# Combine weights from the slot-major logits, token maxima taken ahead of the exponential

## What was changed

Only the slot-major logits are computed, into four banks. ScalarE copies each unit to `comb` in SBUF, and the units' maxima and exponentials read that copy. VectorE takes the maximum over the 8 experts by four `tensor_tensor` maxima; TensorE transposes the result, VectorE reduces it to one maximum for each token, TensorE spreads that over the partitions, and VectorE adds its negative to all of `comb`. ScalarE's exponential then gives the combine weights in place, already with the slots on the partitions, so the transposes in the experts' loop are gone. GpSimd adds up the experts' weights, and TensorE sums over the slots by matmuls with a column of ones.

```diff
             def slot_logits(n):
...
-                        last = nc.tensor.matmul(halves(bank(S0 + u % 2))[:, i, :], l, r, start=m == 0,
+                        last = nc.tensor.matmul(logit_bank(n)[:, i, :], l, r, start=m == 0,
...
-            slot_logits(0)
-            slot_logits(1)
-            pe_logit(pe, "logit00")
-            slot_logits(2)
+            for n in range(PAIRS):
+                slot_logits(n)
             pe.wait_ge(g_lo, lo_of("kp1"))
             pe_unit_transposes(pe, U_SLOT)
-            pe_logit(pe, "logit10")
-            slot_logits(3)
             pe_unit_transposes(pe, U_SLOT + 1)
-            pe_logit(pe, "logit01")
             pe_slot_product(pe, 0)
             pe_unit_transposes(pe, U_SLOT + 2)
-            pe_logit(pe, "logit11")
+            pe_token_max(pe)
             pe_slot_product(pe, 1)
+            pe_token_spread(pe)
             pe_unit_transposes(pe, U_SLOT + 3)
+
+        def pe_token_max(pe):
+            pe.wait_ge(comb_max, 4)
+            for t in range(NT):
+                last = nc.tensor.transpose(halves(bank(Y))[:, 0, t * P:t * P + P], comb_b[:, 0, t * P:t * P + P], ident[:, :])
+            last.then_inc(token_T, 1)
+
+        def pe_token_spread(pe):
+            pe.wait_ge(cmax_ready, 1)
+            for t in range(NT):
+                last = nc.tensor.matmul(halves(bank(Y))[:, 1, t * P:t * P + P], comb_stat[:, 0, t:t + 1].to_broadcast([P, P]),
+                                        ident[:, :], start=True, stop=True)
+            last.then_inc(cbc_ready, 1)
...
             for e in range(E):
                 if e + 1 < E:
                     hidden(e + 1)
-                comb_transpose(e)
                 output(e)
                 if e > 0:
                     combine(e - 1)
+                if e == 2:
+                    pe_token_sums(pe)
...
+            logit_copy(0)
+            logit_copy(1)
             act_unit_exp(act, U_SLOT)
+            logit_copy(2)
             act_unit_exp(act, U_SLOT + 1)
-            act_hi(act, "logit00")
+            logit_copy(3)
             act_unit_hi(act, U_SLOT)
             act_unit_exp(act, U_SLOT + 2)
-            act_hi(act, "logit10")
             act_unit_hi(act, U_SLOT + 1)
             act_unit_exp(act, U_SLOT + 3)
-            act_hi(act, "logit01")
             act_slots(act, 0)
             act_unit_hi(act, U_SLOT + 2)
-            act_hi(act, "logit11")
             act_slots(act, 1)
             act_unit_hi(act, U_SLOT + 3)
-            for half in range(2):
-                act_w2_hi(act, 0, half)
-
-            for t in range(NT):
-                act.wait_ge(cmax_ready, t + 1)
-                nc.scalar.activation(comb[:, t, :], logit[:, t, :], ACT.Exp, bias=comb_stat[:, 0, t:t + 1],
-                                     accum_out=comb_stat[:, 1, t:t + 1]).then_inc(cexp_ready, 1)
+            act_w2_hi(act, 0, 0)
+            for j in range(PAIRS):
+                act.wait_ge(cshifted, j + 1)
+                nc.scalar.activation(comb[:, 2 * j:2 * j + 2, :], comb[:, 2 * j:2 * j + 2, :], ACT.Exp).then_inc(cexp_ready, 1)
+            act_w2_hi(act, 0, 1)
...
             dve_unit_max(dve, U_SLOT)
             dve_unit_max(dve, U_SLOT + 1)
+            dve_task_lo(dve, "kp2")
             dve_unit_inv(dve, U_SLOT)
-            dve_task_lo(dve, "kp2")
+            dve_unit_max(dve, U_SLOT + 2)
             dve_unit_inv(dve, U_SLOT + 1)
-            dve_unit_max(dve, U_SLOT + 2)
+            largest(comb_a[:, :, :], comb[:, 0:2, :], comb[:, 2:4, :])
+            dve_unit_max(dve, U_SLOT + 3)
             dve_unit_lo(dve, U_SLOT)
             dve_unit_inv(dve, U_SLOT + 2)
-            dve_unit_max(dve, U_SLOT + 3)
+            dve_task_lo(dve, "kp3")
+            largest(comb_b[:, :, :], comb[:, 4:6, :], comb[:, 6:8, :])
+            dve.wait_ge(comb_max, 2)
+            largest(comb_a[:, :, :], comb_a[:, :, :], comb_b[:, :, :])
+            dve_unit_inv(dve, U_SLOT + 3)
+            dve.wait_ge(comb_max, 3)
+            largest(comb_b[:, 0, :], comb_a[:, 0, :], comb_a[:, 1, :])
             dve_unit_lo(dve, U_SLOT + 1)
-            dve_task_lo(dve, "kp3")
-            dve_unit_inv(dve, U_SLOT + 3)
+            dve.wait_ge(token_T, 1)
+            nc.vector.tensor_reduce(comb_stat[:, 0, :], bank(Y)[:, 0:N].rearrange("p (t n) -> p t n", t=NT), AX.X, ALU.max,
+                                    negate=True).then_inc(cmax_ready, 1)
             dve_unit_lo(dve, U_SLOT + 2)
-            dve_unit_lo(dve, U_SLOT + 3)
-            for t in range(NT):
-                dve.wait_ge(g_hi, hi_of("logit11"))
-                nc.vector.tensor_reduce(comb_stat[:, 0, t:t + 1], logit[:, t, :], AX.X, ALU.max,
-                                        negate=True).then_inc(cmax_ready, 1)
+            dve.wait_ge(cbc_ready, 1)
+            nc.vector.tensor_copy(comb_b[:, 1, :], bank(Y)[:, N:2 * N]).then_inc(spread_copied, 1)
+            dve.wait_ge(spread_copied, 1)
+            dve.wait_ge(exp_ready, U_HEAD1)
+            for j in range(PAIRS):
+                nc.vector.tensor_tensor(comb[:, 2 * j:2 * j + 2, :], comb[:, 2 * j:2 * j + 2, :],
+                                        comb_b[:, 1, :].unsqueeze(1).to_broadcast([P, 2, N]), ALU.add).then_inc(cshifted, 1)
+                if j == 1:
+                    dve_unit_lo(dve, U_SLOT + 3)
```

More of the change, by code:

```diff
@@ L65 @@
     "kp0": (T0, 1, 1), "kp1": (T1, 1, 1), "kp2": (O0, 1, 1), "kp3": (O1, 1, 1), "rT": (G, 1, 1),
-    "logit00": (Y, 1, 0), "logit10": (G, 1, 0), "logit01": (Y, 1, 0), "logit11": (G, 1, 0),
     "vp0": (T0, 1, 1), "vp1": (T1, 1, 1), "vp2": (O0, 1, 1), "zT": (Y, 1, 1), "vp3": (O1, 1, 1),
@@ L165, in xattn_ffn_kernel @@
         comb_stat = keep("comb_stat", [P, 3, NT], F32)
+        ones = keep("ones", [P, 2], F32)
         x_norm = Norm(keep, sem, "x_norm", NT)
@@ L214, in xattn_ffn_kernel @@
         slots = sb("slots_sb", [P, DT, M], F32)
-        comb = sb("comb", [P, NT, M], F32)
+        comb = sb("comb", [P, E, N], F32)
+        comb_a = xn
+        comb_b = x_in
         combT = sb("combT", [P, 2, 2, N], F32R)
@@ L235, in xattn_ffn_kernel @@
         xr_lo = sb("xr_lo", [P, NT, D], F32R)
-        sb("under_logit", [P, 2 * HT * S - 4 * D + HT * D], F32)
-        logit = sb("logit", [P, NT, M], F32)
         place.close()
@@ L290, in xattn_ffn_kernel @@
         xc_made, xr_made, xr_hi_made, xr_lo_made = sem("xc_made"), sem("xr_made"), sem("xr_hi_made"), sem("xr_lo_made")
-        cmax_ready, cexp_ready, cinv_ready = sem("cmax_ready"), sem("cexp_ready"), sem("cinv_ready")
+        comb_max, spread_copied = sem("comb_max"), sem("spread_copied")
+        logit_copied, comb_step, token_T = sem("logit_copied"), sem("comb_step"), sem("token_T")
+        cmax_ready, cbc_ready, cshifted, cexp_ready = sem("cmax_ready"), sem("cbc_ready"), sem("cshifted"), sem("cexp_ready")
+        csum_ready, cinv_ready, ones_made = sem("csum_ready"), sem("cinv_ready"), sem("ones_made")
         slot_copied = sem("slot_copied")
@@ L297, in xattn_ffn_kernel @@
         eo_part, eo_made, eo_hi_made, eo_lo_made = sem("eo_part"), sem("eo_made"), sem("eo_hi_made"), sem("eo_lo_made")
-        ct_ready, ct_hi, ct_lo, comb_done = sem("ct_ready"), sem("ct_hi"), sem("ct_lo"), sem("comb_done")
+        ct_hi, ct_lo, comb_done = sem("ct_hi"), sem("ct_lo"), sem("comb_done")
         x2_made, x2_biased = sem("x2_made"), sem("x2_biased")
@@ L344, in xattn_ffn_kernel, with logit_bank, unit_scores @@
         SPLITS = ["wq", "wo", "wf0", "wf1", "wf2"]
+        def logit_bank(n):
+            return halves(bank((S0, S1, Y, G)[n]))
+        def unit_scores(u):
+            k = 2 * (u - U_SLOT)
+            return comb[:, k:k + 2, :] if u < U_HEAD1 else halves(bank(S0 + u % 2))
         def pe_unit_transposes(pe, u):
@@ L363, in act_unit_exp @@
             for q in range(2):
-                last = nc.scalar.activation(ex[:, u % 4, q, :], halves(bank(S0 + u % 2))[:, q, :], ACT.Exp,
+                last = nc.scalar.activation(ex[:, u % 4, q, :], unit_scores(u)[:, q, :], ACT.Exp,
                                             bias=neg_max[:, u % 4, q:q + 1], accum_out=row_sum[:, u % 4, q:q + 1])
@@ L373, in dve_unit_max @@
         def dve_unit_max(dve, u):
-            dve.wait_ge(scores_ready, u + 1)
+            if u < U_HEAD1:
+                dve.wait_ge(logit_copied, u - U_SLOT + 1)
+            else:
+                dve.wait_ge(scores_ready, u + 1)
             at_least(dve, exp_ready, u - 3)
-            nc.vector.tensor_reduce(neg_max[:, u % 4, :], halves(bank(S0 + u % 2)), AX.X, ALU.max,
+            nc.vector.tensor_reduce(neg_max[:, u % 4, :], unit_scores(u), AX.X, ALU.max,
                                     negate=True).then_inc(max_ready, 1)
@@ L654, in pe_vp @@
                 last.then_inc(g_ready, 1)
[L656 to L662, removed]
         def pe_slot_product(pe, k):
@@ L690, in slot_logits @@
             def slot_logits(n):
-                u = U_SLOT + n
```

(93 more changed lines are left out.)

## The program it belongs to

```python
logits = jnp.einsum('bnd,esd->bnes', xn, sn)
dispatch = jax.nn.softmax(logits, axis=1)                              # over the tokens
combine = jax.nn.softmax(logits.reshape(b, n, e * s), axis=-1)         # over the slots
slots = jnp.einsum('bnd,bnes->besd', xn, dispatch)
h = jax.nn.gelu(jnp.einsum('besd,edh->besh', slots, w1) + b1, approximate=False)
eo = jnp.einsum('besh,ehd->besd', h, w2) + b2
out = jnp.einsum('bmd,bnm->bnd', eo.reshape(b, e * s, DIM), combine)
```

## Baseline

| | |
|---|---|
| time, median of 3 runs | 221.78 us (221.26 to 221.83) |
| the profiled execution: its time | 222.02 us |
| the profiled execution: span of the slowest core | 220.2 us (the 8 cores: 213.4 to 220.2) |
| granted TensorE clock, mean of each core | 0.976 to 0.999 |
| TensorE busy | 201.4 us (91%) |
| VectorE, ScalarE, GpSimd busy | 151.7, 132.1, 66.3 us |
| moved by DMA | 27.96 MB |

### One profiled run, no edit

One profiled execution on the slowest core, in us unless ns is written; L12 is line 12 of the kernel. 1 busy time (PEld: TensorE's weight loads), 2 busy tenths in 40 slices (PEclk: granted clock), 3 DMA queues, 4 the chain that ended last, 5 costly groups with the idle time before them and its releaser, 6 DMA issues.

```text
span 220.2 us, 4023 instructions; the slowest of 8 cores (213.4 to 220.2 us)
## 1 busy us (share of the span) xinstructions
PE 201.4 (91%) x1428; PEld 183.1 (83%) x1428; DVE 151.7 (69%) x327; ACT 132.1 (60%) x317; POOL 66.3 (30%) x70
## 2 busy tenths in 40 slices
PE   7989899998879999999999999199989999998984
PEld 7979799896769999999999999194667799987973
DVE  1737999746765447887766780786697869876774
ACT  2345733544146679976776662818468999876081
POOL 8590000900023300033113316060836466650000
PEclk9999999999999999999999999769999999999998
DMA  5678998040290003989999999965000000000001
GB/s 117 163 249 150 238 375 301 18 48 0 89 271 24 0 3 128 250 266 180 292 307 295 271 232 298 230 110 109 0 3 1 1 0 3 0 0 3 0 1 51
DMA packets 9174, 27.96 MB, mean 127 GB/s; under 512 B 2242, under 2 KB 5890, under 8 KB 6530
## 3 DMA queue, kind: packets, MB, share of 16 engines
q1 hardware_dynamic: 5698, 23.70, 35.3%
q0 software_dynamic: 2560, 3.15, 11.0%
q10 hardware_dynamic: 896, 0.85, 1.4%
HBM read 25.33 MB, written 0.26 MB: 116 GB/s over the span
## 4 chain that ended last, share of the span: by engine, by line
PE 63%; DVE 23%; issue 7%; ACT 4%; POOL 2%; DVEq 0%; ACTq 0%; POOLq 0%
PE bank L453 29%; PE bank L755 11%; PE bank L474 4%; DVE x L1249 3%; PE bank L707 3%; PE bank L575 3%; PE bank L783 2%; DVE prob_lo L385 2%; PE bank L353 2%; DVE xn L1256 2%; POOL ex L397 1%; DVE q L385 1%; DVE x L1236 1%; PE bank L652 1%; PE bank L598 1%
## 5 line engine op out<-in xcount | busy, mean ns | idle before, releaser
L453 PE MATMUL bank<-slots_sb,ring 128*128 128x128 f32 x256 | 29.9, 275 | 0.0
L453 PEld LDWEIGHTS bank<-slots_sb,ring 128*128 128x128 f32 x256 | 29.3, 192 | 0.0
L397 POOL TENSOR_TENSOR ex<-ex,row_inv 128x512 f32<-128x512 f32 x20 | 20.8, 1040 | 23.5 <-DVE row_inv L382 23.4
L755 PE MATMUL bank<-w_s,h_s 128*128 128x256 f32 x192 | 26.9, 300 | 0.4 <-issue 0.4
L755 PEld LDWEIGHTS bank<-w_s,h_s 128*128 128x128 f32 x192 | 25.4, 206 | 0.8 <-issue 0.8
L388 POOL TENSOR_TENSOR eo_s<-eo_raw,eo_s 128x256 fp32r<-128x256 f32 x7 | 8.3, 1179 | 52.6 <-ACT eo_s L1091 52.6
L364 ACT ACTIVATE ex<-bank,neg_max 128x256 f32<-128x256 f32 x40 | 18.6, 470 | 7.0 <-DVE neg_max L376 6.9
L1080 ACT ACTIVATE ex<-bank,b_sb 128x128 f32<-128x128 f32 x64 | 18.0, 382 | 6.3 <-PE bank L453 6.3
L385 DVE TENSOR_TENSOR w_s<-ring,w_s 128x1024 fp32r<-128x1024 f32 x16 | 19.4, 1219 | 0.7
L376 DVE TENSOR_REDUCE neg_max<-bank 128x2 f32<-128x512 f32 x20 | 13.8, 691 | 8.2 <-PE bank L843 5.2
L1038 ACT ACTIVATE w_s<-ring 128x1024 fp32r<-128x1024 f32 x16 | 16.8, 1067 | 3.7 <-PE bank L755 3.7
(11 more groups left out here) (214 smaller groups left out, 489.3 us busy)
## 6 DMA issues: line engine op xcount, KB each, us to landing
ring<-in_w SPq DMA_DIRECT2D x16, 1024.0 KB, 11.9
k_both<-k POOLq DMA_DIRECT2D x8, 256.0 KB, 5.9
kv_raw<-in_w_kv SPq DMA_DIRECT2D x2, 768.0 KB, 13.1
slot_raw<-in_slots SPq DMA_DIRECT2D x1, 1024.0 KB, 4.9
b_sb<-in_b POOLq DMA_DIRECT2D x8, 128.0 KB, 8.0
ring<-in_w_q SPq DMA_DIRECT2D x1, 1024.0 KB, 17.1
ring<-in_w_out SPq DMA_DIRECT2D x1, 1024.0 KB, 15.1
ring<-in_wf SPq DMA_DIRECT2D x1, 768.0 KB, 17.0
```

Of the source, the lines that this page charges most:

```text
L397: nc.gpsimd.tensor_tensor(ex[:, u % 4, :, :], ex[:, u % 4, :, :], row_inv[:, u % 4, :].unsqueeze(2).to_broadcast([P, 2, N]), ALU.mult).the ...
L453: last = nc.tensor.matmul(dst, l, r, start=i == 0, stop=i == len(prods) - 1)
L755: last = nc.tensor.matmul(bank(O0 + e % 2)[:, 0:D], l, r, start=hc == 0 and i == 0, stop=hc == HT - 1 and i == 2)
```

## Measured

Run time went up by 0.57%.

The changed kernel takes 222.91 us (median of 4 runs, 222.73 to 223.14) against 221.78 us: a ratio of 1.0057, 95% interval 1.0039 to 1.0075. It is slower by about 1.1 us. Repeated on another chip it took 221.74 us where the kernel before took 220.87 us, a ratio of 1.0042 (1.0013 to 1.0072).

The account below looks back on a forecast made before the run. TensorE was taken to bound the changed stretch, with the first expert 1.7 us earlier and little of TensorE's further lead reaching the end because of weight loads. Expected: 221.8 - 1.8 = 220.0 us, range 218.2 to 222.0.

Parts of the forecast that it names:

- Up to the first expert: Slot units before the experts: first product at 72.9 instead of 75.1 us, second 76.6 instead of 78.3, first expert 1.7 us earlier.
- they had covered the hand-offs between engines: Before the first expert: the removed 5.56 us of logits aren't all won, because they covered the slots' softmax hand-offs.
- TensorE 3.0 to 3.4 us ahead at the seventh expert: In the experts: with the transposes gone less what is added, TensorE could lead by 3.0 to 3.4 us.
- a load stream that begins 1.7 us earlier and brings the end 1.8 us forward: Expert weight loads: start about 1.7 us earlier at an unchanged rate; 1.8 us expected in all.
- The gate: Before the last expert's output: ScalarE waits 4.88 us for w_q, TensorE stands 4.22 us; further lead becomes longer waiting.
- The rival: Gaps before the first expert, then longer load waits, lower TensorE's clock: some 3 us cost, 223.0 us; chance of slower 0.14.

## Review

### Why the prediction was wrong

Forecast were 220.0 us, faster, and 218.2 to 222.0 us as the range. Measured were 222.91 us against 221.78 us.

**The main cause, a term that the prediction lacked.** The change gives GpSimd four additions (they sum the experts' combine weights) in the middle of the experts, at 95.8 to 100.9 us, and while they run VectorE's work on the same expert is held up: a split of 0.69 us took 3.36 us, a cast of 0.43 us took 1.50 us. With the additions left out the kernel took 220.14 us, ratio 0.9938 to the kernel before, instead of 1.0057: they cost the changed kernel its gain of 0.6% and made it a loss of 0.6%. Put alone into the kernel before they cost less, 0.5% (222.08 against 221.51 us), and there the mean span over the cores stayed at 217.0 us, while the changed kernel's was 0.9 us above that of the kernel before with them (217.4 against 216.5 us) and 2.4 us below it without them (214.6 against 217.0 us). Why they weigh more in the changed kernel was not isolated. The Trainium skill, "SBUF — State Buffer", section "Who interferes with whom", says that a VectorE instruction with two SBUF inputs contends with a GpSimd instruction that reads SBUF; the traces of both kernels with the additions agree, with 3.36 and 3.37 us for a two-input split. The cast has one input and was stretched as well. The prediction put neither GpSimd's additions nor what they do to VectorE into its sum, and gave no reason for leaving them out. GpSimd was free at that place: in the kernel before it stood idle for 4.75 us there.

**Up to the first expert: the steps held, the gain was smaller.** The prediction put the first product of the slots at 72.9 us, the second at 76.6 and the first expert at 78.6. Measured were 72.68, 76.59 and 78.99 us. The gain at the first expert was 1.1 instead of 1.7 us; 0.2 us of the difference is that the prediction put the old start at 80.3 us, where the trace has 80.13. Removing the token-major logits, 5.56 us of matmuls, won a fifth of them, which fits the prediction's reason that they had covered the hand-offs between engines.

**The step that failed first in time: TensorE 3.0 to 3.4 us ahead at the seventh expert.** The prediction's own terms give less, 1.7 us, plus seven pairs of transposes at 0.22, minus 0.6, or 2.6 us. TensorE was 1.6 us ahead when the seventh expert's output began (132.10 against 133.71 us). The part up to the first expert brought 1.1 us and the missing transposes 0.22 us an expert, 1.5 us in all; against that the sums on TensorE took 0.34 us, and from the second expert's output to the seventh's the changed kernel took 0.53 us longer than the same kernel without the additions.

**The next one: a load stream that begins 1.7 us earlier and brings the end 1.8 us forward.** The first load of the stream went out 1.15 us earlier (82.75 against 83.90 us), but the load of w2 of the sixth expert went out 2.0 us later (104.40 against 102.40 us), because VectorE's split of w2 had waited behind the stretched operations. By the load of w_q, the query weights of the next layer, the stream was 0.5 us ahead in the mean of the cores (118.0 against 118.5 us), where without the additions it was 1.5 us ahead (117.0 us). On the slowest core ScalarE got w_q at 135.21 instead of 136.09 us: 0.9 us earlier. That the late load and this landing hang together is likely in this kernel (without the additions the load went out at 100.1 to 101.1 us, and the latest start on w_q was 133.6 us), but the kernel before with the additions doesn't show it: its load went out at 104.4 to 106.2 instead of 101.2 to 102.4 us, and ScalarE started on w_q no later than without them. So it isn't settled.

**The gate itself was read rightly.** ScalarE waits for the load of w_q ahead of the last expert's work, and the prediction had this wait absorb TensorE's further lead. With ScalarE's split of w_q moved behind the last expert's work, the changed kernel took 217.18 us (ratio 0.9817 to the unaltered kernel before, where the changed kernel as it is has 1.0057) and the kernel before 217.87 us (ratio 0.9863): 2.4% and 1.4%, or about 5.3 and 3.0 us, were this wait and what it brings. With the split moved in both, the changed kernel started the sum with x1, at the end of the experts, 1.5 us earlier in the mean of the cores. A lead that meets a landing it doesn't set turns into idle time: as the kernels stood, TensorE waited 6.03 instead of 4.22 us before the last expert's output.

**The rival's number came in, its mechanism in part.** The prediction named gaps in TensorE ahead of the first expert, then longer waits and a lower clock, as the way to slower, with 223.0 us. That this is close to 222.91 us is partly luck: the clock fell nowhere ahead of the last experts, and the rival had no additions either. Its second half is there. The slowest core reached the sum with x1 1.0 us earlier than before, but then ran a second stretch mostly at 1.2 GHz, at 166 to 174 us, and needed 71.9 instead of 69.8 us to its end: minus 1.0 plus 2.1 is the 1.1 us between the spans. The second stretch is not new: one core of the kernel before has it too and needed 71.7 us, but had come earlier to the sum. It is more frequent: a mean clock under 0.979 was seen on 28 of 112 core records (one core in one run each) of the changed kernel on two chips, on 25 of 224 of the kernel before, and on 1 of 40 without the additions. The slowest core had it in 9 of 14 runs of the changed kernel and in 10 of 28 of the kernel before. Why this stretch comes on one core and not on another with the same waits was not isolated; with the additions moved to the fifth expert it was as frequent (23 of 80), at a ratio of 0.9992.

### What to carry to other kernels

Work moved to an idle GpSimd isn't free: look which VectorE instructions will run beside it, and price it by what those then take; here splits that read two SBUF tiles were stretched, and so were casts that read one. Ahead of any saving, look for the next arrival on the path that the saved engine doesn't set; here one ScalarE instruction that waited for a load ahead of urgent work was worth 3 to 5 us, more than the saving. And read all cores: the fastest cores showed the gain (213.0 against 213.4 us), the metric is the slowest one.

### What the runs showed of the hardware

- VectorE's split did not get in between two back-to-back GpSimd additions: it started at 95.52 us and ended at 98.88 us, after both (95.75 to 98.31 us), 3.36 us for 0.69 us of work, while these two additions took 1.31 us each. The cast behind it, with one SBUF input, took 1.50 instead of 0.43 us beside the third addition; with the additions at a later expert a cast took 2.67 us.
- TensorE's clock fell where it had waited long before the last output and stayed full after short waits: at 0.53 us (two cores), 0.88 and 1.57 us it stayed at 2.4 GHz, at 2.83 us and more it fell to 1.2 GHz on every core of the kernel without additions. But waits of the same length ended either way. In the kernel before one core stayed at full clock after 2.80 us, while another fell after 2.53 us; with the additions at the fifth expert seven cores fell after 3.3 to 3.8 us and one stayed full after 3.32 us.
- In one execution of the changed kernel the two cores without a low stretch in the middle ended at 213.0 and 213.1 us, those with one at 215.8 to 220.0 us, those with two at 218.1 and 221.3 us. ScalarE had waited for w_q for 2.0 to 5.4 us on the cores with low stretches and not at all on the two others, so the difference isn't the clock's alone.
